# A tile of key norms inside each head of the first attention, and its pair loops written out

## The diff under test

The block of 17 tiles becomes one tile (number 0) in its old place, and one tile inside each of the 16 heads: on TensorE after the second transpose step, on VectorE after the fourth low-part copy. The norms use one PSUM bank (`ps_misc`) in place of four. The small matmuls that end a pair move from that bank to columns 256 to 287 of `ps_output`, where the weighting accumulates in columns 0 to 255; TensorE therefore waits for the pair's addition to x (`x_upd`) before the next weighting. VectorE adds the pair to x after the fourth copy, not before it. The loops over the six middle pairs are written out on all three engines.

```diff
-                def key_norms():
-                    for j in range(NT + 1):
...
-                        if k >= 4:
-                            pe.wait_ge(s.z_read, k - 3)
-                        o = z_banks[k % 4][:, 0:D + 2]
...
-                    pe.wait_ge(s.z_read, (b + 1) * (NT + 1))
+                def key_norm(j):
+                    k = b * (NT + 1) + j
+                    t, w = (j, W_IMG if j in IMG_TILES else W_TXT) if j < NT else (MIXED, W_IMG)
+                    pe.wait_ge(s.z_read, k)
+                    cols = slice(t * P, (t + 1) * P)
+                    for c in range(DC):
+                        m = split_mm(mp[:, 0:D + 2], kT_hi[b][:, c, cols], kT_lo[b][:, c, cols],
+                                     g_hi[:, w, c, :], g_lo[:, w, c, :], start=c == 0, stop=c == DC - 1)
+                    m.then_inc(s.z_psum, 1)
...
-                        m = mm(mp[:, 2 * P + k * HD:2 * P + (k + 1) * HD], a_out[:, k, :], sel[:, k, :],
+                        m = mm(op[:, 2 * P + k * HD:2 * P + (k + 1) * HD], a_out[:, k, :], sel[:, k, :],
...
                         a_turn(u, 0, fresh)
                         a_turn(u, 1, fresh)
+                        key_norm(2 * i + k + 1)
                         if k == 0 and not first:
                             a_weigh(i - 1, range(2, NG))
                         a_turn(u, 2, fresh)
...
                     if not first:
                         pe.wait_ge(s.pv_copied, HPC * b + i)
+                        pe.wait_ge(s.x_upd, HEADS * b + 2 * i)
...
-                key_norms()
+                key_norm(0)
                 a_scores(HEADS * b + 1, 1, 0)
                 a_scores(HEADS * b + 1, 1, 1)
-                a_body(0, first=True)
-                with pe.Fori(1, HPC - 1) as i:
-                    a_body(i)
-                a_body(HPC - 1, last=True)
+                for i in range(HPC):
+                    a_body(i, first=i == 0, last=i == HPC - 1)
...
+                def take_norm(j):
+                    k, t = b * (NT + 1) + j, j if j < NT else MIXED
+                    dve.wait_ge(s.z_psum, k + 1)
+                    step(v.tensor_tensor_reduce(junk[:, 0:D], mp[:, 0:D], ctx_t[:, b, t, :], 1.0, 0.0,
+                                                ALU.mult, ALU.add, k_ms[:, b, j:j + 1]))
+                    v.scalar_tensor_tensor(k_ms[:, b, j:j + 1], mp[:, D:D + 1], 2.0, k_ms[:, b, j:j + 1],
+                                           ALU.mult, ALU.add).then_inc(s.z_read, 1)
...
                         for step in range(NG):
                             if k == 1 and not first and step == 2:
                                 pair_lo(i)
-                            if k == 1 and not first and step == 3:
-                                dve.wait_ge(s.inv_ready, HPC * b + i)
-                                add_pair(i - 1)
                             a_copy_pt(u, k, step)
+                        if k == 1 and not first:
+                            dve.wait_ge(s.inv_ready, HPC * b + i)
+                            add_pair(i - 1)
+                        take_norm(2 * i + k + 1)
                         if not last:
                             a_max(u + 2, k, 0)
```

More of the change, by code:

```diff
@@ L241, in perceiver_kernel @@
         mp = ctx.enter_context(nc.psum_tensor("ps_misc", [P, BANK], F32))
-        z_banks = [tp[:, 0, :], tp[:, 1, :], mp[:, :], op[:, :]]
         S = [probs, scores2]
@@ L626, in _ @@
                 pe.wait_ge(s.g_read, 5)
-                def key_norms():
-                    for j in range(NT + 1):
-                        k = b * (NT + 1) + j
-                        t, w = (j, W_IMG if j in IMG_TILES else W_TXT) if j < NT else (MIXED, W_IMG)
-                        if k >= 4:
-                            pe.wait_ge(s.z_read, k - 3)
-                        o = z_banks[k % 4][:, 0:D + 2]
[L636 to L640, removed]
-                    pe.wait_ge(s.z_read, (b + 1) * (NT + 1))
+                def key_norm(j):
[7 more added lines that the diff above has]
+                    m.then_inc(s.z_psum, 1)
                 def a_scores(u, k, j, first=False):
@@ L1551, in add_pair @@
                         dst = x[:, b, bass.ds(k * P + i * HD, HD)]
-                        v.scalar_tensor_tensor(dst, mp[:, 2 * P + k * HD:2 * P + (k + 1) * HD], inv_sum[:, k, 0:1], dst,
+                        v.scalar_tensor_tensor(dst, op[:, 2 * P + k * HD:2 * P + (k + 1) * HD], inv_sum[:, k, 0:1], dst,
                                                ALU.mult, ALU.add).then_inc(s.x_upd, 1)
@@ L1587, in _ @@
                     a_max(HEADS * b, 0, part)
-                key_norms()
+                take_norm(0)
                 if b == 0:
```

## The computation

```python
# first attention: 16 heads of width 16, masked by position
scores = einsum('bhqd,bhkd->bhqk', qh, kh) / sqrt(hd)
scores = where(causal, scores, -10000.)
attn = softmax(scores, axis=-1)
x = x + einsum('bhqk,bhkd->bhqd', attn, vh)
...
# second attention: keys normed over all 2048 projected values
ms = mean(square(ctx @ k_w + k_b), axis=-1)      # text rows; image rows with ki_w, ki_b
k = (ctx @ k_w + k_b) * rsqrt(ms + eps) * scale
```

## The kernel as it stood

| | |
|---|---|
| median of 3 runs | 1064.1 us |
| the profiled execution, its span | 1067.65 us, 1065.2 us |
| PE (TensorE matmul) busy | 935.8 us, 88% |
| DVE (VectorE) busy | 601.2 us, 56% |
| ACT (ScalarE) busy | 487.8 us, 46% |

### One profiled run, no edit

How to read it: one execution, slowest core, us unless ns; L and a number is a source line. 1 busy time by engine, 2 the same in 40 slices (tenths; PEclk the granted TensorE clock), 3 DMA queues, 4 the chain that set the end, 5 groups by cost and what they waited for, 6 DMA issues and landing times.

```text
span 1065.2 us, 17923 instructions
## 1 busy us (share of the span) xinstructions
PE 935.8 (88%) x6021; PEld 831.9 (78%) x6021; DVE 601.2 (56%) x1498; ACT 487.8 (46%) x841; POOL 320.1 (30%) x598
## 2 busy tenths in 40 slices
PE   4878889888988874768999999999999999999866
PEld 3867777777777761646899999999999999999745
DVE  4247887868778736243654454554454554455544
ACT  3342565544556511036554554454554454554422
POOL 0000000000000000027777777777777773000000
PEclk9899999989999976679999999999999999999977
DMA  4470000000000002022111101111101111003100
GB/s 148 162 232 1 1 0 0 0 1 1 1 0 0 1 0 79 1 113 94 29 33 43 38 30 37 45 39 37 35 30 37 45 39 32 20 15 107 47 0 10
DMA packets 35025, 42.11 MB, mean 40 GB/s; under 512 B 4496, under 2 KB 28848, under 8 KB 34096
## 3 DMA queue, kind: packets, MB, share of 16 engines
q1 hardware_dynamic: 30768, 32.77, 9.7%
q0 software_dynamic: 1920, 4.72, 1.4%
q10 hardware_dynamic: 2304, 4.20, 1.0%
HBM read 33.53 MB, written 8.14 MB: 39 GB/s over the span
## 4 chain that ended last, share of the span: by engine, by line
PE 49%; DVE 2%; ACT 1%; issue 0%; DVEq 0%
PE ps_output L529 6%; PE ps_output L530 6%; PE ps_output L531 6%; PE ps_scores L531 5%; PE ps_scores L530 5%; PE ps_scores L529 5%; PE ps_transposed L902 5%; PE ps_misc L937 3%; PE ps_misc L834 2%; PE ps_misc L946 1%; PE ps_misc L927 1%; PE ps_scores L1063 1%; PE ps_transposed L841 0%; PE ps_output L1079 0%; PE ps_scores L1097 0%
## 5 line engine op out<-in xcount | busy, mean ns | idle before, releaser
L529 PE MATMUL ps_output<-c_hi,pT_hi 128*128 128x256 f32 x512 | 152.1, 297 | 0.1
L530 PE MATMUL ps_output<-c_hi,pT_lo 128*128 128x256 f32 x512 | 144.7, 283 | 0.0
L531 PE MATMUL ps_output<-c_lo,pT_hi 128*128 128x256 f32 x512 | 144.4, 282 | 0.0
L1203 ACT ACTIVATE aT_p_hi<-ps_transposed 128x512 fp32r<-128x512 f32 x128 | 71.5, 596 | 121.2 <-PE ps_transposed L661 121.0
L529 PE MATMUL ps_scores<-kT_hi,f_hi 128*128 128x512 f32 (+1 forms) x320 | 116.5, 364 | 1.3 <-DVE scores L1728 1.1
L438 POOL TENSOR_SCALAR ctx_t<-ctx_t,m_rest 128x256 f32<-128x256 f32 x2 | 1.9, 935 | 381.4 <-DVE x_resid L1552 381.4
L531 PE MATMUL ps_scores<-kT_lo,f_hi 128*128 128x512 f32 (+1 forms) x320 | 112.6, 352 | 0.0
L530 PE MATMUL ps_scores<-kT_hi,f_lo 128*128 128x512 f32 (+1 forms) x320 | 112.4, 351 | 0.0
L1544 DVE TENSOR_TENSOR aT_p_lo<-ps_transposed,aT_p_hi 128x512 fp32r<-128x512 f32 x128 | 83.6, 685 | 29.6 <-ACT aT_p_hi L1203 29.6
L529 PEld LDWEIGHTS ps_output<-c_hi,pT_hi 128*128 128x128 f32 x512 | 97.0, 189 | 1.1 <-issue 0.3
L1281 ACT ACTIVATE ps_scores<-ps_scores,bt 128x1024 f32<-128x1024 f32 x32 | 34.8, 1087 | 137.1 <-PE ps_scores L531 137.1
(11 more groups left out here) (334 smaller groups left out, 2240.2 us busy)
## 6 DMA issues: line engine op xcount, KB each, us to landing
scratch_kw<-kst ACTq DMA_DIRECT2D x16, 256.0 KB, 3.8
kwT<-scratch_kw SPq DMA_DIRECT2D x16, 256.0 KB, 2.7
ctx_t<-in_ctx_dram SPq DMA_DIRECT2D x2, 1664.0 KB
gw<-in_L_xattn_k_w_dram SPq DMA_DIRECT2D x8, 256.0 KB, 3.0
gw<-in_L_xattn_ki_w_dram SPq DMA_DIRECT2D x8, 256.0 KB, 4.3
qw<-in_L_xattn_q_w_dram SPq DMA_DIRECT2D x1, 2048.0 KB, 8.1
r_bc<-scratch_r SPq DMA_DIRECT2D x2, 1024.0 KB, 5.9
vw<-in_L_xattn_v_w_dram SPq DMA_DIRECT2D x16, 128.0 KB, 2.2
```

Of the source, the lines that this page charges most:

```text
L529: mm(o, l_hi, r_hi, start=start, stop=False, skip_group_check=not group)
L530: mm(o, l_lo, r_hi, start=False, stop=False, skip_group_check=not group)
L531: return mm(o, l_hi, r_lo, start=False, stop=stop, skip_group_check=not group)
L1203: sc.activation(aT_p_hi[:, 4 * step:4 * step + 4, k, :], tp[:, step % 2, :].rearrange("p (t n) -> p t n", n=P), ACT.Copy).then_inc(s.pt_hi, 1)
```

## A guess before measuring

No engine is full in the first attention; TensorE, ScalarE and VectorE hand a chain to each other. 1064.1 - 20 removed + 18 added back = 1062 us, put at 1061; range 1052 to 1070.

## Measured

Change in run time: -0.75%.

The kernel after the change takes 1056.46 us (median of 4 runs, 1055.13 to 1056.55) against 1063.82 us before (4 runs on the same chip). The ratio is 0.9925, with a 95% interval of 0.99 to 0.995: 7.4 us faster. Ten further runs in a later measurement took 1054.94 us (median), 0.9922 (0.9898 to 0.9946) of 19 runs of the kernel before on the same chip. Against ten more of its runs there (1061.26 us) they come to 0.994.

What follows compares the result with a forecast made beforehand.

Steps and rivals of the forecast that it cites:

- What was removed: Start of each batch: second head's scores come about 10.6 us earlier, less 0.6 us; 10 us a batch, 20 in all.
- The second head pays nothing: Pair's second head: the tile vanishes in waits of 1.08 us on TensorE and 0.41 us on VectorE before its maximum.
- The first head pays for both engines: Pair's first head: tile costs add up, 0.74 on TensorE + 0.55 on VectorE = 1.3 us; twelve middle pairs give 15.5.
- The ends of the batches: First and last pairs of a batch: each pays one of the two engines' tile costs, 2.6 us together.
- the wait for x: TensorE's wait for the addition to x before the next weighting: may cost 0.15 us.
- one of the two terms: Either 0.74 us (TensorE's tile) or 0.55 us (VectorE's part), charged to a batch's first and last pairs.
- The loops: Written-out pair loop: may return as much as the 0.15 us that the wait for the addition to x costs.

## Afterwards

### Why the prediction was right, and which of its terms was off

**The forecast.** It was 1061 us, with a range of 1052 to 1070; 1056.5 us was measured. It held that the change takes about 20 us out at the start of the two batches and puts about 18 back inside the heads. The traces show 19.4 us out and about 16 back, so the moved work accounts for some 3 of the 7.4 us gained: the norms in one block kept the softmax chain from starting, and most of what was moved, though not all, lengthens the chain again. Most of the rest goes, by an estimate below, with the clock that TensorE was granted. With the tiles inside the heads left out altogether the kernel took 1042.2 us, so the block was worth 18 us against 1061.0 before on that chip, and the moved tiles give back 10 to 14 us of it.

**What was removed, right.** The estimate was 10 us a batch. The first two heads' maxima of a batch stood 16.4 us apart with the block (16.8 in the first batch, where the scores ahead of the block ran at the lower clock level) and stand 6.7 us apart now at full clock: 9.7 us a batch.

**The second head pays nothing, right.** TensorE waited 1.08 us where the tile goes, and VectorE had a wait ahead of its maximum. With only the second heads' tiles kept, the kernel took 1040.8 us, no more than with none (1042.2), and a middle pair took 15.96 to 16.00 us in both.

**The first head pays for both engines, right in kind and too large.** The term that was off is the 1.3 us for each middle pair (0.74 for TensorE and 0.55 for VectorE, simply added). The period grew by 0.95 us, from 16.02 to 16.97. TensorE's 0.72 us is paid in full, since the tile and the weighting stand ahead of the third transpose step, and both chains go through that step. VectorE's 0.54 us was not on the only chain: before the change VectorE's second maximum began 0.04 us after TensorE had finished the scores it reads, so VectorE was being held there, by 0.27 us in all. Its extra work used up that wait first. With the take moved out of the way, into VectorE's earlier idle time, the pair took 16.70 us: 0.27 us less and not 0.54. The difference between 1.3 and 0.95, over 12 middle pairs, is 4 us that the forecast charged too much.

**The ends of the batches, too small, and the wait for x in the wrong place.** The prediction charged the last pair of a batch one of the two terms, about 0.65 us, and gave the wait for the addition to x 0.15 us in each pair. In the middle pairs it costs nothing: 1.5 us of scores stand between the small matmuls and the weighting, before and after alike, and VectorE's addition is done by then. At the end of a batch no scores are left, and TensorE stands 1.31 us and 1.20 us in the trace, until VectorE has added the pair to x behind its fourth copy. Together with the last pair's tiles an end costs about 2 us more than with only the loops written out (an estimate from 17.3 us against 20.0 at nearly the same clock, and 25.4 against 28.5 to 29.0 less what a lower clock can explain), some 3 us in all beyond what was forecast. So two errors of 4 and 3 us nearly cancel, and that the forecast lies so near the sum below is luck in that much. The wait comes of the small results and the weighting now sharing a PSUM bank. The Trainium skill (PSUM — Partial Sum Buffer, "PSUM bank collisions raise a hardware error") says that two engines must not touch one bank in the same 32 partitions at once, disjoint columns included. No run here shows a collision, and placing the addition earlier again was not tried.

**The loops.** They were expected to give back as much as that wait. Written out alone they gave 1059.4 us against 1061.0, ratio 0.9993 (0.9964 to 1.0022), and 0.04 us a pair, 0.5 us in all.

**The sum with the clock taken out.** Out: 2 x 9.7 = 19.4 us for the block. In: 0.76 us for each first pair and 5.25 for the six periods behind it (96.22 to 101.47 us, both at full clock; one of the first two grew by only some 0.6 us), 12.0 in all, and about 4 at the ends of the batches. That is some 3 us faster, close to the forecast of 3, and close to the fastest runs of both on one chip (1056.6 and 1053.4 us). Runs there whose mean granted clock was the same lie 4 to 5 us apart (five of the kernel before at 0.946 average 1059.7 us, four of the kernel after 1054.8; at 0.943 eight and two, 1062.1 and 1058.1). So the placement is worth 3 to 5 us.

**The rest, the clock.** In the first attention the two traces of the kernel before have 20 us each at the lower level, those of the kernel after 10 and 7, and a microsecond there costs about 0.45 us (1.5 us for a fall of 3.4 in the middle pairs). That is 4 to 6 us between these traces; over all runs on that chip the mean granted clock was 0.9435 before (29 runs) and 0.9463 after (10 runs), which by the same price is 3 us. Whether the change brings it about stays open. In the middle pairs the kernel with hardware loops had a fall in three stretches of four, and the kernels with written-out loops in none, whether all, some or none of the tiles were in the heads; so filled gaps are not the reason there. That the loops are was not shown either. The one trace with only the loops written out has 3 us at the lower level and a first attention of 290.4 us, as short as the kernel after; but it is of the fastest of ten runs, and their median, 1059.4 us, is not clearly below that of the kernel before.

### What to carry to other kernels

A piece of work that is moved from a block into a chain is priced place by place: ahead of a step that every chain goes through it costs its full length, inside a wait it costs nothing, and on an engine that runs beside another it costs only what exceeds the other's lead. So before durations are added up, look at whether the next instruction started exactly when a different engine's result came (here 0.04 us behind it), even where the view shows no idle time. And a new semaphore wait is looked for first at the ends of a loop, where the work that hid it in the middle is missing. A gain under 1% is set beside the granted clock of both kernels before it is credited to the change: here that took 7.4 us down to 3 to 5.

### What the runs showed of the hardware that was not expected

The granted clock of TensorE falls to half for 3 to 4 us in stretches that repeat the same work at 1.00 before and after. In the kernel before, windows of 4 us in the first batch:

```profile
156.00:160.00 4.00, 3.02 (x16) 2.41 (x17) 3.75 (x9) 3.96 (x8) 0.00 (x0) 0.90 0.00 0
160.00:164.00 4.00, 4.00 (x21) 3.56 (x21) 1.81 (x4) 0.00 (x0) 0.00 (x0) 0.67 0.00 0
164.00:168.00 4.00, 4.00 (x32) 3.74 (x31) 3.08 (x7) 2.18 (x4) 0.00 (x0) 1.00 0.00 0
```

In windows of 2 us the lowest was 0.50 (160 to 162 us), and TensorE's longest wait in the pair before the fall was 1.08 us. The engine had been busy 3.0 of the 4 us in which the fall begins, as it was in every pair at that place, and in most pairs nothing fell. At half, the 1.2 GHz level, the scores of 512 columns start 0.43 us apart, at full clock 0.23. The falls stand elsewhere in the second trace of the same kernel, and ten executions of the kernel with written-out loops spread from 1053.9 to 1066.3 us, 1.2%, on one chip. At the ends of the batches TensorE is busy for only 0.2 to 0.4 us of some 2 us (0.41 from 217.37 to 219.37 us in the kernel before), and there the clock fell within 7 us in 15 of the 16 ends of the eight traces. The Trainium skill (TensorE: Matmul & The Clock Gate, "What's actually happening") says that the throttled level is the default, that activity releases it, and that the place where a starting kernel comes to full speed varies from run to run. These traces show such variation in the middle of a kernel, by falls that begin at 159 and 313 us in one trace and at 323 us in the other. For a change worth under 1% that spread is as large as the effect, and periods read from the trace at full clock (16.02, 16.70, 16.97 us, each repeated within 0.04 from the third pair on) tell kernels apart which single times do not.
